# Expert second products: w2 as the fixed operand, 256 rows moving, results transposed back

**Profile.** One profiled execution on the slowest core, in us unless ns is written; L12 is line 12 of the kernel. 1 busy time (PEld: TensorE's weight loads), 2 busy tenths in 40 slices (PEclk: granted clock), 3 DMA queues, 4 the chain that ended last, 5 costly groups with the idle time before them and its releaser, 6 DMA issues. The chain is left out here.

```text
span 1313.8 us, 30310 instructions
## 1 busy us (share of the span) xinstructions
PE 1052.9 (80%) x10339; PEld 940.7 (72%) x10339; DVE 780.2 (59%) x2523; ACT 649.4 (49%) x1338; POOL 448.5 (34%) x581
## 2 busy tenths in 40 slices
PE   5846899999997669999999588620899999999960
PEld 5735777887876557788787477510899999999950
DVE  5456488868865866777777466712444444444427
ACT  0132477757753726777776221210656565555520
POOL 5716566746710032222221046640122222222220
PEclk8967899969986879999999766755899999999985
DMA  9934777756631265665665244415788888888819
GB/s 255 174 80 113 158 160 168 164 128 139 146 68 45 74 162 136 148 146 134 144 149 107 55 132 126 123 48 128 218 244 238 239 241 249 223 231 247 246 58 310
DMA packets 144145, 208.62 MB, mean 159 GB/s; under 512 B 39610, under 2 KB 107322, under 8 KB 143868
## 3 DMA queue, kind: packets, MB, share of 16 engines
q1 hardware_dynamic: 131356, 186.63, 55.6%
q0 software_dynamic: 9024, 18.53, 5.3%
q10 hardware_dynamic: 3616, 1.55, 0.6%
HBM read 144.22 MB, written 55.34 MB: 152 GB/s over the span
## 5 line engine op out<-in xcount | busy, mean ns | idle before, releaser
L708 DVE TENSOR_REDUCE qkv_w_mt_ps<-qkv_w_s_ps 69x6 f32<-69x414 f32 x256 | 150.9, 590 | 120.2 <-PE qkv_w_s_ps L820 120.1
L1570 POOL DMA_INDIRECT y_scratch<-moe_y,moe_place x84 | 80.8, 962 | 270.1 <-DVE moe_y L1637 257.9
L820 PE MATMUL qkv_w_s_ps<-qkv_w_ks,qkv_w_qs 96*69 96x140 f32 x1536 | 163.6, 244 | 8.7 <-DMA qkv_w_ks<-parts_scratch 7.2
L1683 PE MATMUL moe_down<-moe_w,moe_ht 128*128 128x192 f32 x1008 | 170.6, 326 | 0.0
L607 ACT ACTIVATE qkv_w_qs<-qkv_w_mt_ps,qkv_w_parity 24x414 fp32r<-24x414 f32 x256 | 140.1, 594 | 58.5 <-PE qkv_w_mt_ps L844 52.4
L1683 PEld LDWEIGHTS moe_down<-moe_w,moe_ht 128*128 128x128 f32 x1008 | 162.8, 190 | 0.0
L1602 ACT ACTIVATE moe_ht<-moe_up,moe_b 128x256 f32<-128x256 f32 x252 | 105.4, 473 | 113.5 <-PE moe_up L1674 111.2
L820 PEld LDWEIGHTS qkv_w_s_ps<-qkv_w_ks,qkv_w_qs 96*69 96x69 f32 x1536 | 124.9, 146 | 36.4 <-issue 6.7
L624 ACT ACTIVATE qkv_w_pt<-qkv_w_st_ps 69x414 f32<-69x414 f32 x256 | 128.1, 513 | 13.0 <-PE qkv_w_st_ps L853 9.9
L1617 DVE TENSOR_TENSOR moe_lo<-moe_raw,moe_hi 128x768 fp32r<-128x768 f32 x42 | 40.2, 958 | 156.3 <-ACT moe_hi L1584 156.3
L853 PE MATMUL qkv_w_st_ps<-qkv_w_qs,qkv_w_ks 128*69 128x140 f32 x768 | 103.8, 246 | 22.2 <-ACT qkv_w_qs L607 22.2
(11 more groups left out here) (235 smaller groups left out, 2560.7 us busy)
## 6 DMA issues: line engine op xcount, KB each, us to landing
moe_w<-w2T_dram SPq DMA_DIRECT2D x42, 576.0 KB, 4.2
qkv_w_qs<-parts_scratch SPq DMA_DIRECT2D x192, 105.0 KB, 4.5
qkv_w_ks<-parts_scratch SPq DMA_DIRECT2D x96, 210.0 KB, 5.0
moe_raw<-w1T_dram SPq DMA_DIRECT2D x42, 384.0 KB, 3.9
moe_raw<-w1T_dram SPq DMA_DIRECT2D x84, 192.0 KB, 4.4
parts_scratch<-qkv_w_high SPq DMA_DIRECT2D x32, 420.0 KB, 2.5
parts_scratch<-qkv_w_low SPq DMA_DIRECT2D x32, 420.0 KB, 3.0
moe_xr<-queue_scratch SPq DMA_DIRECT2D x42, 193.0 KB, 2.6
```

What stands on the lines that cost most here:

```text
L708: dve.tensor_reduce(nm[b2][:, 6 * half:6 * half + 6], s_ps[half][0:SEQ, 0:6 * PITCH].rearrange("p (h t) -> p h t", t=PITCH)[:, :, 0:SEQ], ...
L820: mm = pe.matmul(s_ps[half][0:SEQ, PITCH * j:PITCH * j + 2 * PITCH], qs[k][0:PARTS, x, p, PITCH * b:PITCH * b + SEQ], ks_all[k][0:PARTS, a ...
L1570: pool.indirect_dma_start(y_d, bass.IndirectOffsetOnAxis(place[t % 3][:, j:j + 1], 0), y[k][:, j, :], None).then_inc(stored[k], 16)
L1683: mm = pe.matmul(down[j % 2][:, 0:C], ht[k][:, s, P * j:P * j + P], w2[t % 3][:, s, :], start=(s == 0), stop=(s == 5))
```

**Starting point.**

| what | value |
|---|---|
| time, median of 3 runs | 1309.54 us (1302.02 to 1311.72) |
| time of the profiled execution | 1315.54 us |
| its span | 1313.8 us |
| TensorE busy over the span | 1052.9 us (80%) |
| ScalarE, VectorE, GpSimd busy | 649.4, 780.2, 448.5 us |
| stretch 1000 to 1100 us (inside the experts): TensorE busy | 99.03 us, 718 products |
| same stretch: VectorE, ScalarE busy | 46.60, 60.02 us |
| same stretch: granted TensorE clock, DMA share, rate | 1.00, 0.86, 243 GB/s |

**Reference program.**

```python
logits = t @ gate_w.T + gate_b
top_val, top_idx = jax.lax.top_k(logits, TOPK)          # 2 of 8
...
for e in range(E):
    he = jax.nn.gelu(t @ w1[e].T + b1[e], approximate=False)
    ye = he @ w2[e].T + b2[e]                            # 768 -> 192
    out = out + cw[:, e:e + 1] * ye
return x + out.reshape(b, n, d)
```

**Modification.** w2 becomes the fixed operand in two blocks, 128 and 64 of the 192 output channels, and the tile's 256 hidden rows move past it. The result has channels on partitions, so b2 is one number per partition; it comes with b1 in one small load (`b12`, ring of four) and the broadcast load of b2 goes. VectorE evicts both blocks with the bias added (`turned`), TensorE transposes them back one tile later (`turn_back`), and VectorE copies the rows out of one PSUM bank (`result`). The load of w2 waits for `down_done` in place of `y_done`. The turned input rows `ta` and `tc` now share one bank.

```diff
-                    if t > 2:
-                        sp.wait_ge(gelu_done, 6 * t - 12)
-                    sp.dma_start(b1[k][:, :], d["b1T"][bass.ds(e, 1)].rearrange("a p s -> (a p) s")).then_inc(b1_in[k], 16)
-                    if t > 2:
-                        sp.wait_ge(y_done, SUB * (t - 2))
+                    if t > 3:
+                        sp.wait_ge(gelu_done, 6 * t - 18)
+                        sp.wait_ge(yt_done, 2 * t - 6)
+                    sp.dma_start(b12[t % 4][:, :], d["b12"][bass.ds(e, 1)].rearrange("a p s -> (a p) s")).then_inc(b_in[t % 4], 16)
+                    if t > 2:
+                        sp.wait_ge(down_done, t - 2)
                     sp.dma_start(w2[k][:, :, :], ...).then_inc(w2_in[k], 16)
-                    sp.dma_start(b2[k][:, :], d["b2"][bass.ds(e, 1), :]....partition_broadcast(P)).then_inc(b2_in[k], 16)
...
+                def turned(t):
+                    dve.wait_ge(down_done, t + 1)
+                    dve.wait_ge(b_in[t % 4], 16 * (t // 4 + 1))
+                    if t > 1:
+                        dve.wait_ge(back_done, t - 1)
+                    dve.tensor_scalar(yt[t % 2][:, 0, :], down[t % 2][:, 0:SLOTS], b12[t % 4][:, 6:7], None, ALU.add).then_inc(yt_done, 1)
+                    dve.tensor_scalar(yt[t % 2][0:CB, 1, :], down[t % 2][0:CB, SLOTS:2 * SLOTS], b12[t % 4][0:CB, 7:8], None, ALU.add).then_inc(yt_done, 1)
                 def result(t):
                     k = t % 2
                     after(dve, stored[k], 16 * SUB * (t // 2))
-                    dve.wait_ge(b2_in[t % 3], 16 * (t // 3 + 1))
-                    for j in range(SUB):
-                        dve.wait_ge(down_done, SUB * t + j + 1)
-                        dve.tensor_tensor(y[k][:, j, :], down[j % 2][:, 0:C], b2[t % 3][:, :], ALU.add).then_inc(y_done, 1)
+                    dve.wait_ge(back_done, t + 1)
+                    dve.tensor_copy(y[k][:, :, :], back[:, 0:SUB * C].rearrange("p (j c) -> p j c", c=C)).then_inc(y_done, SUB)
...
                     if t > 0:
-                        result(t - 1)
+                        turned(t - 1)
+                    if t > 1:
+                        result(t - 2)
+                turned(LAST)
+                result(LAST - 1)
                 result(LAST)
...
                 def fall(t):
-                    for j in range(SUB):
-                        after(pe, y_done, SUB * t + j - 1)
-                        for s in range(6):
-                            mm = pe.matmul(down[j % 2][:, 0:C], ht[k][:, s, P * j:P * j + P], w2[t % 3][:, s, :],
-                                           start=(s == 0), stop=(s == 5))
-                        mm.then_inc(down_done, 1)
+                    if t > 1:
+                        pe.wait_ge(yt_done, 2 * t - 2)
+                    for s in range(6):
+                        pe.matmul(o[:, 0:SLOTS], w2[t % 3][:, s, 0:P], ht[k][:, s, :], start=(s == 0), stop=(s == 5))
+                    for s in range(6):
+                        mm = pe.matmul(o[0:CB, SLOTS:2 * SLOTS], w2[t % 3][:, s, P:C], ht[k][:, s, :], start=(s == 0), stop=(s == 5))
+                    mm.then_inc(down_done, 1)
+                def turn_back(t):
+                    k = t % 2
+                    pe.wait_ge(yt_done, 2 * t + 2)
+                    if t > 0:
+                        pe.wait_ge(y_done, SUB * t)
+                    for j in range(SUB):
+                        pe.transpose(back[:, C * j:C * j + P], yt[k][:, 0, P * j:P * j + P], ident[:, :])
+                        mm = pe.transpose(back[:, C * j + P:C * j + C], yt[k][0:CB, 1, P * j:P * j + P], ident[0:CB, 0:CB])
+                    mm.then_inc(back_done, 1)
...
                     if t > 0:
                         fall(t - 1)
+                    if t > 1:
+                        turn_back(t - 2)
                 fall(LAST)
+                turn_back(LAST - 1)
+                turn_back(LAST)
```

More of the change, by code:

```diff
@@ L1500, in experts @@
         w2 = [m.sb(f"w2_{k}", [P, 6, C]) for k in range(3)]
-        b1 = [m.sb(f"b1_{k}", [P, 6]) for k in range(3)]
-        b2 = [m.sb(f"b2_{k}", [P, C]) for k in range(3)]
+        b12 = [m.sb(f"b12_{k}", [P, 8]) for k in range(4)]
         xf = m.sb("xf", [P, 2, SLOTS])
@@ L1506, in experts @@
         ht = [m.sb(f"ht{k}", [P, 6, SLOTS]) for k in range(2)]
+        yt = [m.sb(f"yt{k}", [P, 2, SLOTS]) for k in range(2)]
         y = [m.sb(f"y{k}", [P, SUB, C]) for k in range(2)]
-        ta = m.psum("ta", [P, 512])
-        tc = m.psum("tc", [P, 512])
+        tx = m.psum("tx", [P, 512])
+        ta, tc = tx[:, 0:SLOTS], tx[:, SLOTS:2 * SLOTS]
+        back = m.psum("back", [P, 512])
         up = [m.psum(f"up{k}", [P, 512]) for k in range(4)]
@@ L1512, in experts @@
         const_in = m.sem("const_in")
-        w1_in, w2_in, b1_in, b2_in, x_in = ([m.sem(f"{n}{k}") for k in range(3)] for n in ("w1_in", "w2_in", "b1_in", "b2_in", "x_in"))
+        w1_in, w2_in, x_in = ([m.sem(f"{n}{k}") for k in range(3)] for n in ("w1_in", "w2_in", "x_in"))
+        b_in = [m.sem(f"b_in{k}") for k in range(4)]
+        yt_done, back_done = m.sem("yt_done"), m.sem("back_done")
         (t_done, xf_done, hi_done, lo_done, xh_done, xl_done, up_done, gelu_done, down_done, y_done) = (
@@ L1541, in load @@
                         sp.dma_start(raw[k][CB * half:CB * half + CB, 1, :], w[P:C, :]).then_inc(w1_in[k], 16)
+                    if t > 3:
+                        sp.wait_ge(gelu_done, 6 * t - 18)
+                        sp.wait_ge(yt_done, 2 * t - 6)
+                    sp.dma_start(b12[t % 4][:, :], d["b12"][bass.ds(e, 1)].rearrange("a p s -> (a p) s")).then_inc(b_in[t % 4], 16)
                     if t > 2:
-                        sp.wait_ge(gelu_done, 6 * t - 12)
-                    sp.dma_start(b1[k][:, :], d["b1T"][bass.ds(e, 1)].rearrange("a p s -> (a p) s")).then_inc(b1_in[k], 16)
-                    if t > 2:
-                        sp.wait_ge(y_done, SUB * (t - 2))
+                        sp.wait_ge(down_done, t - 2)
                     sp.dma_start(w2[k][:, :, :], d["w2T"][bass.ds(e, 1)].rearrange("a p s c -> (a p) s c")).then_inc(w2_in[k], 16)
-                    sp.dma_start(b2[k][:, :], d["b2"][bass.ds(e, 1), :].rearrange("a c -> (a c)").partition_broadcast(P)).then_inc(b2_in[k], 16)
                 load(0)
@@ L1588, in affine @@
                     after(act, xl_done, 2 * t)
-                    act.activation(xf[:, 0, :], ta[:, 0:SLOTS], ACT.Identity, scale=gain[:, 0:1], bias=gain[:, 1:2]).then_inc(xf_done, 1)
-                    act.activation(xf[:, 1, :], tc[:, 0:SLOTS], ACT.Identity, scale=gain[:, 2:3], bias=gain[:, 3:4]).then_inc(xf_done, 1)
+                    act.activation(xf[:, 0, :], ta, ACT.Identity, scale=gain[:, 0:1], bias=gain[:, 1:2]).then_inc(xf_done, 1)
+                    act.activation(xf[:, 1, :], tc, ACT.Identity, scale=gain[:, 2:3], bias=gain[:, 3:4]).then_inc(xf_done, 1)
                 weights_hi(0)
@@ L1596, in _ @@
                     k = t % 2
-                    act.wait_ge(b1_in[t % 3], 16 * (t // 3 + 1))
+                    act.wait_ge(b_in[t % 4], 16 * (t // 4 + 1))
                     if t > 1:
-                        act.wait_ge(down_done, SUB * (t - 1))
+                        act.wait_ge(down_done, t - 1)
                     for j in range(6):
                         act.wait_ge(up_done, 6 * t + j + 1)
-                        act.activation(ht[k][:, j, :], up[j % 4][:, 0:SLOTS], ACT.Gelu, bias=b1[t % 3][:, j:j + 1]).then_inc(gelu_done, 1)
+                        act.activation(ht[k][:, j, :], up[j % 4][:, 0:SLOTS], ACT.Gelu, bias=b12[t % 4][:, j:j + 1]).then_inc(gelu_done, 1)
                         if j == 1 and t < LAST:
@@ L1676, in fall @@
                 def fall(t):
-                    k = t % 2
+                    k, o = t % 2, down[t % 2]
                     pe.wait_ge(w2_in[t % 3], 16 * (t // 3 + 1))
                     pe.wait_ge(gelu_done, 6 * t + 6)
-                    for j in range(SUB):
-                        after(pe, y_done, SUB * t + j - 1)
-                        for s in range(6):
-                            mm = pe.matmul(down[j % 2][:, 0:C], ht[k][:, s, P * j:P * j + P], w2[t % 3][:, s, :],
-                                           start=(s == 0), stop=(s == 5))
-                        mm.then_inc(down_done, 1)
+                    if t > 1:
[10 more added lines that the diff above has]
+                        pe.wait_ge(y_done, SUB * t)
+                    for j in range(SUB):
+                        pe.transpose(back[:, C * j:C * j + P], yt[k][:, 0, P * j:P * j + P], ident[:, :])
+                        mm = pe.transpose(back[:, C * j + P:C * j + C], yt[k][0:CB, 1, P * j:P * j + P], ident[0:CB, 0:CB])
+                    mm.then_inc(back_done, 1)
                 transposes(0)
@@ L1814, in lay_out @@
         out[name] = wide.reshape(P, 2, C)
-    for name in ("ln1_g", "ln1_b", "ln2_g", "ln2_b", "gate_b", "b2"):
```

(6 more changed lines are left out.)

**After the run.** Run time went up by 26.5%.

The changed kernel takes 1652.03 us (1649.82 to 1664.68, 4 runs) against 1307.79 us for the kernel before in the same comparison: a ratio of 1.2652, 95% interval 1.2588 to 1.2715. The forecast was a gain of some 26 us; the outcome is a loss of 344 us. The profiled execution has a span of 1648.0 us, and the expert stage now runs from about 930 to 1600 us.

A forecast was written before the change was run, and what follows sets the result against it. The prediction took the expert stage to be bound by TensorE's slot and a ScalarE/VectorE loop of nearly equal length, 7.3 us a slot: 1309.5 - 31 + 4 = about 1283 us, range 1270 to 1303.

The forecast's parts named there:

- the slot as the longer of two loops: Expert stage: TensorE's slot of 7.1 us and a ScalarE/VectorE loop of about 7.15 us meet, taken as 7.3 us a slot.
- TensorE's work (7.1 us): Expert stage: TensorE's slot falls from 7.93 us, by 1.26 us less for second products and at most 0.44 us more for transposes.
- 4 us for the last two tiles: Tail of the expert stage: scatters of the last two tiles all follow the last product, about 4 us more.
- the DMA share would rise from 0.86 to 0.90: Loads: 5% less moved without the broadcast bias, w2's load released earlier by the products; share from 0.86 to about 0.90.
- 7.3 us a slot: Expert stage: slot taken where two loops of equal length meet; against 8.06 us on average, 0.76 us x 41 = 31 us saved.
- Twelve products in place of 24: TensorE's second products: 24 of 192 columns (0.157 us each) replaced by 12 of 256 columns (0.209 us each).
- 1.26 us less: TensorE's second products a tile: from 3.77 us to 2.51 us, if a product's time goes with its columns.
- The slot of 8.06 us: Expert stage before the change: average slot, from 58 products a slot and 718 in 100 us.
- 0.44 us at most: TensorE: four transposes back a tile, cost put at no more than another 0.44 us.
- The second loop at 7.15 us: Expert stage: rise, ScalarE's gelu, split, gelu, affine, then VectorE's low part of the next rows; about 7.15 us, not shortened.
- The rival that the prediction named: Expert stage: ScalarE's waits for w1 (22.6 us) enter the bounding loop, slot near 8 us, 1313 us; no chance of its own.

**Why the prediction was wrong.**

**The main cause.** The change lost 344 us (1652 against 1308), and most of it comes from a wait that the change doesn't mention. Results of a tile were scattered one tile later; GpSimd computed a tile's place numbers behind the previous tile's scatters; and the load queue waited for the place numbers before it refilled the row buffer, with w1's load behind it in order. The loop is: result, scatter, places, load of w1, split, gelu, affine, rows, result. Before, a turn took 16.21 us and served two tiles; in the changed kernel it took 16.55 us and served one, where a tile had taken about 8. Making the places ahead of the scatters, with nothing else altered, brought the changed kernel from 1652 to 1414 us. The kernel before with its results one tile later took 1612 us (one run), and with the places made early as well 1306 us, the time of before. So it is not the late result, but the loads tied to it. The two costs don't add up, because the longer loop hides the other: the loop alone costs 300 us in the kernel before, and TensorE's longer work alone about 102 us.

**The step that failed: the slot as the longer of two loops.** The prediction took TensorE's work (7.1 us) and ScalarE's and VectorE's (7.15 us) and put the loop through the places and the loads at nothing. Of the later results it followed only their reader, the scatter, and charged 4 us for the last two tiles; what stands behind the scatter in GpSimd's program, and who waits for that, it left out. It also said that w2's load would be released earlier and that the DMA share would rise from 0.86 to 0.90. The queue's wait for w2's buffer was indeed gone (70.6 us before), but the queue is in order and stood at another wait in the same function: for the places, 12.0 us from 940 to 1260 us before and 221.2 us after. The DMA share fell to 0.39. Even the two-tile loop of before, 8.1 us a tile with hardly any slack in the turn read (VectorE waited 0.28 us for a product in it), leaves no room for the 7.3 us a slot that the sum used; that is read from one turn and wasn't tried.

**Twelve products in place of 24: a miscount.** The prediction took 24 second products from the trace before and 12 from the code after. The code before also has 12 (two halves of six); the trace lists each float32 product twice (1008 records for 42 tiles). With the same count on both sides there are 24 records before and 24 after, and a record now moves 256 columns instead of 192. The term "1.26 us less" was in truth 1.65 us more at full clock (5.42 against 3.77 us a tile), before any transposes back. The Trainium skill, "FP8 and Floating Point Precision", section "TensorE Precision Notes", says that true float32 makes four passes through the array; the trace agrees, since two records of about two cycles a column each make four: a record of 256 columns takes about 0.226 us (5.42 / 24), and 256 columns twice at 2.4 GHz are 0.213 us. With the places early, cutting the moving rows from 256 to 192 took 55 us off (1414 to 1360) and 1.29 us a tile off the second products, which shows that columns are most of what is paid; 0.36 us a tile against the kernel before stay unexplained. Even with the places early the change lost 8%. The slot of 8.06 us, from 718 records at 58 a slot, should read 8.08; over 41 tiles that is under 1 us.

**The transposes back.** They were put at 0.44 us at most, the time of the four transposes of the input rows. From the first of them to the next rise TensorE took 0.93 us a tile (1108.51 to 1109.44 in the changed kernel with the places early). With 192 of 256 rows moving, the kernel still took 47 us more than before; 0.93 x 42 = 39 us would be the transposes, and 0.36 x 42 = 15 us the unexplained part above; these 54 us are an estimate from one slot. Why a transpose back takes twice as long as one of the input rows wasn't tried.

**The second loop at 7.15 us.** The loop over gelu, affine and rows was read rightly, but it never became the bound: with the places early TensorE was busy 100.00 of 100 us with a slot of 10.45 us.

**The rival that the prediction named** had the right place and the wrong size. It had the waits for w1 move into the loop that bounds and put that at 1313 us, with the waits as long as before. They went from 22.6 us (0.9 us at a time) to 358.8 us (9.4 us at a time), because it was not the transfer that took longer (3.9 us from issue to landing before, 3.8 after) but its issue that came later.

**The clock** was not a cause. In the slot read in full, most of the first twelve records of the second products ran at clock 0.50, and the trace gives 7.11 us for them instead of 5.42. But in the tile at 1066 us they ran wholly at 1.00, in 5.42 us, and the slot was 16.61 us all the same; and from 960 to 1580 us VectorE waited for TensorE's second products and transposes back for only 1.0 us in all. With the places early the granted clock was 1.00 from 1000 to 1250 us.

**What to carry to other kernels.**

When a result is moved one step later in a pipeline, list everything that stands behind its readers in their engines' programs, and what other engines wait for there: a small job such as computing addresses, placed behind a wait for results, can hold up all loads. Count how many tiles a loop through several engines spans: one step's delay can halve that number, and so double what the loop costs a tile. Take a count on both sides of a change from the same source, code or trace, because one float32 product is two records here. And an operand swap is priced by moving columns: 192 channels as the fixed operand are two blocks that each pay for all 256 rows, while 256 rows as the fixed operand are two full blocks that pay for 192 columns.

**What the runs showed of the hardware.**

Each float32 product stands as two records, the float32r products and the transposes as one; a float32 record takes about 2 cycles for each moving column at full clock (0.226 us for 256 columns; for 192 columns 0.172 us, and 0.157 us in the kernel before), and a block of 64 output channels is no cheaper than one of 128 (both about 2.7 us for twelve records of 256 columns). With the slower loop the two states of the clock alternated inside many tiles: 0.50 in the first second products after a rest of 3.9 us and 1.00 in the last ones. In the tile at 1066 us, after a rest of 2.07 us, the clock stayed at 1.00 through all of them.
